# Moving the prefix sums of three routed groups behind the output product, into free columns of its accumulation bank

## The chip, the core and the metric

The kernel runs on one core of a Trainium2 chip. The core has five engines that each follow their own list of instructions and wait for one another through semaphores: TensorE (PE in the profile; its weight loads are PEld), VectorE (DVE), ScalarE (ACT), GpSimd (POOL) and SyncE (SP, which here only starts transfers). TensorE writes its results into PSUM, which has eight banks of 512 fp32 columns; the kernel calls it `ps` and gives bank numbers as its second index. The metric is device microseconds of one execution; lower is better. Three runs of the kernel before are given.

## The reference

The program is one transformer layer on 4 x 1024 tokens of 256 features: cross attention (16 heads of 64, 64 context rows per batch), then a mixture of eight experts with the best two per token, and a shared expert. Cut to what matters:

```python
x = x + xattn(layernorm(x), ctx)                  # q k^T, softmax, v, Wo, bo
xf = layernorm(x).reshape(-1, D)                  # 4096 tokens
scores = softmax(xf @ gate_w.T)                   # 8 experts
_, idx = top_k(scores + gate_b, 2)
rw = zeros((T, E)).at[rows, idx].add(scores[rows, idx])
oe = silu((xf @ w1 + b1) * (xf @ w3 + b3)) @ w2 + b2     # per expert
z = silu((xf @ sw1 + sb1) * (xf @ sw3 + sb3)) @ sw2 + sb2
return x + (sum_e rw * oe + z)
```

The kernel computes the experts only for the tokens that chose them. For that every (token, expert) pair needs a slot, and a slot is the number of tokens ahead of it that chose the same expert: a prefix sum over tokens, which is what the change moves.

## The kernel before, in words

**Tiling.** The 4096 tokens are 32 tiles of 128 (`NT = 32`). Before the tiles run, the weights are folded with the context into `A` (for the scores) and `U` (for the output); each is kept as a high and a low part (`Ah`, `Al`, `Uh`, `Ul`, all in the buffer `AU`), and a product of two split operands takes three matmuls (helper `product`, L1289).

**The tile loop.** It is a software pipeline written out by hand: step `s` of `tile_step` handles tile `s` at its first stage and tiles `s-1` to `s-6` at later ones, on every engine at once. On TensorE a step holds, in this order: scores of tile s-1 (half of them), router logits of tile s-6 (L1335), the other half of the scores, the transposes of the rows of tile s (L1320, into bank 0), the transposes of the probabilities of tile s-3 (L1351, banks 3 and 4), the output product of tile s-4 (24 matmuls of 256 columns into bank 5) and the transposes of the second layer norm's rows of tile s-5 (L1379, called T2 below, into bank 0). VectorE's step holds the row sums and their reciprocals of tile s-2, the copy of the logits of tile s-6 out of bank 0 (L1048), statistics, the score maxima of tile s-1, the low part of the transposed rows of tile s (`xTl`, L1078, read out of bank 0), the low part of the transposed probabilities (L1088), and the residual addition of tile s-4 that gives `x2` (L1101, read out of bank 5) with its statistics (L1103, L1106). GpSimd then computes that tile's reciprocal deviation and its shift `nm2` (L617 to L621), and ScalarE applies them (L779). Each engine works its list in order; there is no scheduler.

**The routed groups.** Tiles 0 to 7, 8 to 15 and 16 to 23 are three early groups (`GROUPS`); the last eight tiles are routed after the loop. A group that ends at tile b is routed on VectorE in six stages, one at the end of each of the steps b+6 to b+11. Stage 4 writes `chosen`, the 0/1 table of choices. In step b+11 (19, 27 and 35) TensorE computes the prefix sums: nine small bf16 matmuls in the helper `ranks` (L1296 and L1299), 72 columns or fewer. VectorE copies the 72 columns to `rank` (L1093), and stage 5 (L1030 to L1034) makes slots of them. GpSimd scatters the records to those slots from the next step on.

**The tail of the loop.** From step 32 on there are no new tiles. ScalarE and VectorE then also split the first experts' weights (`high13` L907 and `low13` L1173, both after the tile's work in a step). Behind the loop VectorE routes the last eight tiles, and TensorE goes through 20 shared units, 71 routed units and 12 shared ones.

**Bank 0.** It holds, one after another within a step, the router logits, the transposed rows of tile s, in steps 19, 27 and 35 the prefix sums, and the transposed rows of T2.

Of the kernel before, what the change touches and what calls it, by code (L numbers as in the profile page):

```python
# [20 lines left out]
def wait(eng, sem, n):  # L21

    if not isinstance(n, int) or n > 0:
        eng.wait_ge(sem, n)


def xattn_moe(nc, x, ctx, Wq, Wk, Wv, Wo, bo, gate_w, gate_b, w1, b1, w3, b3, w2, b2,
              sw1, sb1, sw3, sb3, sw2, sb2, out):
    B, N, D = x.shape
    _, NK, DC = ctx.shape  # L30
# [3 lines left out]
    E, _, H = w1.shape  # L34
    TOP = 2
    T = B * N
    NT = T // P
# [23 lines left out]
    NREST = NT - 24  # L61
    STAGES = 6
# [17 lines left out]
    with stack:  # L80
# [900 lines left out]
        def _(dve):  # L981
# [54 lines left out]
            def tile_step(s, par):  # L1036
# [53 lines left out]
                for g, (a, b) in enumerate(GROUPS):  # L1090
                    if s == b + 6 + STAGES - 1:
                        dve.wait_ge(rank_ok, g + 1)
                        dve.tensor_copy(rank[:, 0:b - a + 1, :].rearrange("p t e -> p (t e)"), ps[:, 0, 0:(b - a + 1) * E]).then_inc(rank_copied, 1)  # L1093
                t = s - 4
                if has(t, NT):
                    p = par
                    wait(dve, O_ok, t + 1)
                    wait(dve, xres_in[p], before(t) + 16)
                    wait(dve, x2_out[p], before(t))
                    wait(dve, xn2_ok, t - 1)  # L1100
                    dve.tensor_tensor(x2[:, p, :], ps[:, 5, 0:D], xres[:, p, :], ALU.add).then_inc(x2_ok, 1)  # L1101
                    wait(dve, x2_ok, t + 1)
                    dve.bn_stats(st2[:, p, :], x2[:, p, :]).then_inc(st2_ok, 1)  # L1103
                    wait(dve, st2_ok, t + 1)
                    wait(dve, nm2_ok, t - 1)
                    dve.bn_aggr(mv2[:, p, :], st2[:, p, :]).then_inc(mv2_ok, 1)  # L1106

# [172 lines left out]
        def _(pe):  # L1280
# [13 lines left out]
            def ranks(bank, chosen, n):  # L1294

                pe.matmul(ps[:, bank, 0:(n + 1) * E], tri[:, :], chosen[:, 0:n + 1, :].rearrange("p t e -> p (t e)"), start=True, stop=False,  # L1296
                          skip_group_check=True)
                for t in range(n):
                    last = pe.matmul(ps[:, bank, (t + 1) * E:(n + 1) * E], ones[:, :],  # L1299
                                     chosen[:, t:t + 1, :].to_broadcast([P, n - t, E]), start=False, stop=(t == n - 1),  # L1300
                                     skip_group_check=True)
                return last

            def tile_step(s, par):
# [48 lines left out]
                for g, (a, b) in enumerate(GROUPS):  # L1353
                    if s == b + 6 + STAGES - 1:
                        pe.wait_ge(chosen_ok, g + 1)
                        pe.wait_ge(xTl_ok, min(s + 1, NT))
                        pe.wait_ge(lg_ok, s - 5)
                        ranks(0, chosen, b - a).then_inc(rank_ok, 1)
                t = s - 4
                if has(t, NT):  # L1360
                    p = par
                    b = t // TPB
                    wait(pe, pTl_ok, 2 * t + 2)
                    wait(pe, x2_ok, t)
                    product(ps[:, 5, 0:D],
                            lambda k, part: (pTh, pTl)[part][:, p, k * P:(k + 1) * P],
                            lambda k, part: (Uh, Ul)[part][:, bass.ds(b, 1), k, :].rearrange("p a d -> p (a d)"),
                            NJ).then_inc(O_ok, 1)
                t = s - 5
                if has(t, NT):  # L1370
# [4 lines left out]
                    for g, (a, b) in enumerate(GROUPS):  # L1375
                        if s == b + 6 + STAGES - 1:
                            pe.wait_ge(rank_copied, g + 1)
# [123 lines left out]
            ranks(7, rest_chosen, NREST).then_inc(rank_ok, 1)  # L1501
# [26 lines left out]
```

## Time and profile before

| | |
|---|---|
| timed runs | 734.46, 738.93, 741.14 us (median 738.93) |
| profiled execution, first to last instruction | 726.6 us |
| around the span, median of the runs less the span | 12.3 us |
| TensorE matmul busy | 670.8 us, 92% |
| VectorE busy | 537.5 us, 74% |
| ScalarE busy | 401.2 us, 55% |
| GpSimd busy | 429.4 us, 59% |
| share of the chain that ended last | PE 67%, DVE 11%, issue 9%, POOL 5%, ACT 4%, DMA 3% |

The profiled execution's whole time is not given apart from its span; the three timed runs stand 7.9 to 14.5 us above it. The chain of waits is followed back from the last instruction, at each step to what released it. "issue" in it is time in which the engine waited for nothing that the profile could name; where an instruction waits for several semaphores of other engines, such a wait can stand there too. The granted clock is that of TensorE: 1.00 is 2.4 GHz and 0.50 is 1.2 GHz.

### The profile page before, as it was taken

What the parts mean: (1) busy time and instruction counts of PE and PEld (TensorE: products, weight loads), DVE (VectorE), ACT (ScalarE), POOL (GpSimd) and SP (SyncE); (2) the same over time, 40 slices, a digit from 0 to 9 for tenths busy, and PEclk for the clock granted to TensorE, in tenths of its full rate; (3) what the DMA queues carried; (4) which work ended last, traced back from release to release, by engine and by line L of the source; (5) the groups of instructions that cost most, each with busy time, mean ns of one, the idle gap of its engine ahead of it and who ended that gap; (6) DMA issues with size and microseconds to landing.
All of it is one profiled execution on the core that took longest, in us unless ns stands there. A gap on an engine that the chain in (4) does not pass through costs nothing.

```text
span 726.6 us, 16827 instructions
## 1 busy us (share of the span) xinstructions
PE 670.8 (92%) x4614; PEld 627.2 (86%) x4615; DVE 537.5 (74%) x1106; ACT 401.2 (55%) x1308; POOL 429.4 (59%) x514
## 2 busy tenths in 40 slices
PE   7996789999999999984799999999999999999976
PEld 6785679998888889874698999999999999999975
DVE  6966588888978888757889766666666666666696
ACT  5975577877767768745544444444444444444432
POOL 4544465454468768665444346677777777775391
PEclk9989899999999999997999999999999999999999
DMA  8301223336526886546731334454444444455594
GB/s 243 82 15 51 80 74 97 100 115 188 164 78 122 201 136 121 138 103 127 126 75 41 82 50 72 74 74 72 72 73 72 72 72 72 72 102 101 146 405 190
DMA packets 77046, 79.03 MB, mean 109 GB/s; under 512 B 21739, under 2 KB 70229, under 8 KB 76981
## 3 DMA queue, kind: packets, MB, share of 16 engines
q1 hardware_dynamic: 56932, 53.66, 28.9%
q0 software_dynamic: 15760, 18.96, 16.0%
q10 hardware_dynamic: 4288, 5.64, 2.3%
q8 instruction: 29, 0.48, 0.3%
q14 instruction: 37, 0.30, 0.2%
HBM read 47.22 MB, written 31.01 MB: 108 GB/s over the span
## 4 chain that ended last, share of the span: by engine, by line
PE 67%; DVE 11%; issue 9%; POOL 5%; ACT 4%; DMA 3%; SPq 0%; DVEq 0%; ACTq 0%; POOLq 0%
PE ps L1289 56%; PE ps L1480 4%; PE ps L1351 3%; PE ps L1472 2%; PE ps L1335 1%; DVE uv L1215 1%; DMA xin<-in_x 1%; DVE hTl L1202 1%; DVE AU L1141 1%; POOL xrow L726 1%; DVE w13l L1173 1%; PE ps L1320 1%; DMA wk_raw<-in_L_xattn_Wk 1%; DMA acc_scratch<-yrow,slots 1%; ACT AU L818 1%
## 5 line engine op out<-in xcount | busy, mean ns | idle before, releaser
L733 POOL DMA_INDIRECT acc_scratch<-yrow,slots x71 | 112.7, 1588 | 75.3 <-ACT yrow L938 57.2
L938 ACT ACTIVATE yrow<-ps,slots 128x256 f32<-128x256 f32 x71 | 33.8, 475 | 147.5 <-PE ps L1289 147.5
L1289 PE MATMUL ps<-AU,pTh 128*128 128x256 f32 x512 | 101.6, 290 | 0.0
L1215 DVE TENSOR_TENSOR uv<-ps,b 128x704 f32<-128x704 f32 x71 | 63.3, 891 | 47.8 <-PE ps L1289 47.8
L1289 PE MATMUL ps<-w13h,uxTh 128*128 x284 | 97.7, 344 | 0.0
L1289 PE MATMUL ps<-AU,xTh 128*128 128x512 f32 x256 | 95.4, 417 | 0.0
L1289 PE MATMUL ps<-w13h,uxTl 128*128 x284 | 91.6, 322 | 0.0
L1289 PE MATMUL ps<-w13l,uxTh 128*128 x284 | 91.3, 322 | 0.0
L676 POOL DMA_INDIRECT slots_scratch<-record,slot x64 | 65.7, 1027 | 42.5 <-DMA slots_scratch<-record,slot 29.3
L726 POOL DMA_INDIRECT xrow<-xn_scratch,slots x71 | 69.8, 984 | 27.2 <-issue 19.8
L1289 PEld LDWEIGHTS ps<-AU,pTh 128*128 128x128 f32 x512 | 82.6, 192 | 0.0
L804 ACT ACTIVATE prob<-ps,nmax 128x64 f32<-128x64 f32 x256 | 76.5, 339 | 4.3 <-DVE nmax L1066 4.3
L628 POOL TENSOR_TENSOR prob<-prob,hinv 128x1024 f32<-128x1024 f32 x32 | 61.0, 1906 | 24.9 <-DVE hinv L1044 24.7
L1289 PE MATMUL ps<-AU,pTl 128*128 128x256 f32 x256 | 72.9, 285 | 0.0
L1289 PE MATMUL ps<-w2h,hTh 128*128 x213 | 63.0, 296 | 0.0
L1289 PE MATMUL ps<-w2l,hTh 128*128 x213 | 60.3, 283 | 0.0
L1289 PE MATMUL ps<-w2h,hTl 128*128 x213 | 60.0, 282 | 0.0
L1218 DVE TENSOR_TENSOR hid<-uv 128x352 f32<-128x352 f32 x103 | 57.3, 556 | 3.5
L804 ACT ACTIVATION_READ_ACCUMULATOR prob<-ps,nmax 128x1 f32 x256 | 59.7, 233 | 0.0
L1197 DVE TENSOR_TENSOR uxTl<-ps,uxTh 128x256 fp32r<-128x256 f32 x71 | 30.1, 424 | 39.5 <-ACT uxTh L957 39.4
L1202 DVE TENSOR_TENSOR hTl<-ps,hTh 128x384 fp32r<-128x384 f32 x103 | 57.2, 556 | 0.4 <-ACT hTh L962 0.4
L1289 PEld LDWEIGHTS ps<-AU,xTh 128*128 128x128 f32 x256 | 48.9, 191 | 8.7
(241 smaller groups left out, 2002.1 us busy)
## 6 DMA issues: line engine op xcount, KB each, us to landing
sums<-acc_scratch SPq DMA_DIRECT2D x16, 512.0 KB, 11.5
w_raw<-in_L_ffn_w SPq DMA_DIRECT2D x16, 352.0 KB, 4.2
xin<-in_x SPq DMA_DIRECT2D x32, 128.0 KB, 2.6
xres<-in_x SPq DMA_DIRECT2D x32, 128.0 KB, 3.0
acc_scratch<-x SPq DMA_DIRECT2D x32, 128.0 KB, 2.1
xn_scratch<-xn SPq DMA_DIRECT2D x32, 128.0 KB, 2.6
xn2T_scratch<-xn2T SPq DMA_DIRECT2D x32, 128.0 KB
xrow<-xn2T_scratch SPq DMA_DIRECT2D x32, 128.0 KB, 2.4
```

The source lines that it names most:

```text
L628: pool.tensor_tensor(heads, heads, hinv[:, p, :].unsqueeze(2).to_broadcast([P, HEADS, NK]), ALU.mult).then_inc(norm_ok, 1)
L676: pool.indirect_dma_start(slots_dram, bass.IndirectOffsetOnAxis(ap=slot[:, k, t:t + 1], axis=0), record[:, t, k, :], None).then_inc(scat_o ...
L726: pool.indirect_dma_start(xrow[:, m, :], None, xn2_dram, bass.IndirectOffsetOnAxis(ap=slots[:, u, 0:1], axis=0)).then_inc(gather_in[m], 16)
L733: pool.indirect_dma_start(acc_dram[u % 2], bass.IndirectOffsetOnAxis(ap=slots[:, u, 0:1], axis=0), yrow[:, m % YRING, :], None, compute_op ...
L804: act.activation(prob[:, p, h * NK:(h + 1) * NK], ps[:, s_bank(p) + h // 8, h % 8 * NK:(h % 8 + 1) * NK], ACT.Exp, bias=nmax[:, p, h - HS: ...
L938: act.activation(yrow[:, y, :], ps[:, 6 + m % 2, 0:D], ACT.Copy, scale=slots[:, bass.ds(u, 1), 1].bitcast(F32)).then_inc(y_ok, 1)
L1197: dve.tensor_tensor(uxTl[:, p, :], xT, f32(uxTh[:, p, :]), ALU.subtract).then_inc(uxTl_ok, 1)
L1202: dve.tensor_tensor(hTl[:, :], ps[:, 5, 0:H3], f32(hTh[:, :]), ALU.subtract).then_inc(hTl_ok, 1)
L1215: dve.tensor_tensor(uv[:, :, :], ps[:, 1 + 2 * p:3 + 2 * p, 0:H], bias, ALU.add).then_inc(bias_ok, 1)
L1218: dve.tensor_tensor(hid[:, p, 0:H], uv[:, 0, :], uv[:, 1, :], ALU.mult).then_inc(z_ok, 1)
L1289: last = pe.matmul(out, stationary(k, a), moving(k, b), start=(k == 0 and i == 0), stop=(k == n - 1 and i == len(PARTS) - 1 and not more))
L1480: last = pe.transpose(ps[:, 5, k * P:(k + 1) * P], hid[:, p, k * P:(k + 1) * P], ident[:, :])
```

## The change

The nine matmuls of a group's prefix sums no longer stand between the transposes of the probabilities and the output product, writing bank 0; they stand between the output product and T2, and write columns 256 to 327 of bank 5, whose columns 0 to 255 hold the output product. Their waits for `xTl_ok` and `lg_ok` (bank 0 read out) go; the wait for `chosen_ok` stays. T2 no longer waits for `rank_copied`; the output product of the next step does. On VectorE the addition that makes `x2` now waits for `rank_ok` as well, and the copy to `rank` stands behind that tile's statistics, not in front of the addition. The prefix sums of the last eight tiles are as they were.

```diff
--- before.py
+++ after.py
@@ -1087,10 +1087,6 @@
                         wait(dve, pTh_ok, 2 * t + h + 1)
                         dve.tensor_tensor(pTl[:, p, cols], ps[:, 3 + h, :], f32(pTh[:, p, cols]),
                                           ALU.subtract).then_inc(pTl_ok, 1)
-                for g, (a, b) in enumerate(GROUPS):
-                    if s == b + 6 + STAGES - 1:
-                        dve.wait_ge(rank_ok, g + 1)
-                        dve.tensor_copy(rank[:, 0:b - a + 1, :].rearrange("p t e -> p (t e)"), ps[:, 0, 0:(b - a + 1) * E]).then_inc(rank_copied, 1)
                 t = s - 4
                 if has(t, NT):
                     p = par
@@ -1098,12 +1094,19 @@
                     wait(dve, xres_in[p], before(t) + 16)
                     wait(dve, x2_out[p], before(t))
                     wait(dve, xn2_ok, t - 1)
+                    for g, (a, b) in enumerate(GROUPS):
+                        if s == b + 6 + STAGES - 1:
+                            dve.wait_ge(rank_ok, g + 1)
                     dve.tensor_tensor(x2[:, p, :], ps[:, 5, 0:D], xres[:, p, :], ALU.add).then_inc(x2_ok, 1)
                     wait(dve, x2_ok, t + 1)
                     dve.bn_stats(st2[:, p, :], x2[:, p, :]).then_inc(st2_ok, 1)
                     wait(dve, st2_ok, t + 1)
                     wait(dve, nm2_ok, t - 1)
                     dve.bn_aggr(mv2[:, p, :], st2[:, p, :]).then_inc(mv2_ok, 1)
+                for g, (a, b) in enumerate(GROUPS):
+                    if s == b + 6 + STAGES - 1:
+                        dve.tensor_copy(rank[:, 0:b - a + 1, :].rearrange("p t e -> p (t e)"),
+                                        ps[:, 5, D:D + (b - a + 1) * E]).then_inc(rank_copied, 1)
 
             dve.wait_ge(zeros_ok, 1)
             for k in (kTh, kTl):
@@ -1291,12 +1294,12 @@
                 return last
 
 
-            def ranks(bank, chosen, n):
-
-                pe.matmul(ps[:, bank, 0:(n + 1) * E], tri[:, :], chosen[:, 0:n + 1, :].rearrange("p t e -> p (t e)"), start=True, stop=False,
+            def ranks(out, chosen, n):
+
+                pe.matmul(out, tri[:, :], chosen[:, 0:n + 1, :].rearrange("p t e -> p (t e)"), start=True, stop=False,
                           skip_group_check=True)
                 for t in range(n):
-                    last = pe.matmul(ps[:, bank, (t + 1) * E:(n + 1) * E], ones[:, :],
+                    last = pe.matmul(out[:, (t + 1) * E:(n + 1) * E], ones[:, :],
                                      chosen[:, t:t + 1, :].to_broadcast([P, n - t, E]), start=False, stop=(t == n - 1),
                                      skip_group_check=True)
                 return last
@@ -1350,31 +1353,29 @@
                             j = h * (NJ // 2) + i
                             last = pe.transpose(ps[:, 3 + h, i * P:(i + 1) * P], prob[:, p, j * P:(j + 1) * P], ident[:, :])
                         last.then_inc(PT_ok, 1)
-                for g, (a, b) in enumerate(GROUPS):
-                    if s == b + 6 + STAGES - 1:
-                        pe.wait_ge(chosen_ok, g + 1)
-                        pe.wait_ge(xTl_ok, min(s + 1, NT))
-                        pe.wait_ge(lg_ok, s - 5)
-                        ranks(0, chosen, b - a).then_inc(rank_ok, 1)
                 t = s - 4
                 if has(t, NT):
                     p = par
                     b = t // TPB
                     wait(pe, pTl_ok, 2 * t + 2)
                     wait(pe, x2_ok, t)
+                    for g, (_, end) in enumerate(GROUPS):
+                        if s == end + 6 + STAGES:
+                            pe.wait_ge(rank_copied, g + 1)
                     product(ps[:, 5, 0:D],
                             lambda k, part: (pTh, pTl)[part][:, p, k * P:(k + 1) * P],
                             lambda k, part: (Uh, Ul)[part][:, bass.ds(b, 1), k, :].rearrange("p a d -> p (a d)"),
                             NJ).then_inc(O_ok, 1)
+                for g, (a, b) in enumerate(GROUPS):
+                    if s == b + 6 + STAGES - 1:
+                        pe.wait_ge(chosen_ok, g + 1)
+                        ranks(ps[:, 5, D:D + (b - a + 1) * E], chosen, b - a).then_inc(rank_ok, 1)
                 t = s - 5
                 if has(t, NT):
                     p = (par + 1) % 2
                     wait(pe, xn2_ok, t + 1)
                     wait(pe, lg_ok, t)
                     wait(pe, xTl_ok, s + 1 if has(s, NT) else NT)
-                    for g, (a, b) in enumerate(GROUPS):
-                        if s == b + 6 + STAGES - 1:
-                            pe.wait_ge(rank_copied, g + 1)
                     for k in range(KD):
                         last = pe.transpose(ps[:, 0, k * P:(k + 1) * P], xn2[:, p, k * P:(k + 1) * P], ident[:, :])
                     last.then_inc(T2_ok, 1)
@@ -1498,7 +1499,7 @@
             for s in range(3):
                 unit_step(s, s)
             pe.wait_ge(chosen_ok, len(GROUPS) + 1)
-            ranks(7, rest_chosen, NREST).then_inc(rank_ok, 1)
+            ranks(ps[:, 7, 0:(NREST + 1) * E], rest_chosen, NREST).then_inc(rank_ok, 1)
             unit_steps(pe, unit_step, begun=3)
```

On TensorE in step 19, before: the transposes of the probabilities, the prefix sums, the first matmul of the output product (which begins at the last row).

```order
L1351 MATMUL ps<-ident,prob 128x128 [waits pTl_ok]
L1351 MATMUL ps<-ident,prob 128x128 x3
L1296 MATMUL ps<-chosen,tri 128x72 [waits lg_ok,xTl_ok,chosen_ok]
L1299 MATMUL ps<-chosen,ones 128x64
L1299 MATMUL ps<-chosen,ones 128x56
L1299 MATMUL ps<-chosen,ones 128x48
L1299 MATMUL ps<-chosen,ones 128x40
L1299 MATMUL ps<-chosen,ones 128x32
L1299 MATMUL ps<-chosen,ones 128x24
L1299 MATMUL ps<-chosen,ones 128x16
L1299 MATMUL ps<-chosen,ones 128x8
L1289 MATMUL ps<-AU,pTh 128x256 [waits x2_ok,pTl_ok]
```

On TensorE in step 19, now: the last matmul of the output product, the prefix sums, T2, and then step 20.

```order
L1292 MATMUL ps<-AU,pTh 128x256
L1299 MATMUL ps<-chosen,tri 128x72 [waits chosen_ok]
L1302 MATMUL ps<-chosen,ones 128x64
L1302 MATMUL ps<-chosen,ones 128x56
L1302 MATMUL ps<-chosen,ones 128x48
L1302 MATMUL ps<-chosen,ones 128x40
L1302 MATMUL ps<-chosen,ones 128x32
L1302 MATMUL ps<-chosen,ones 128x24
L1302 MATMUL ps<-chosen,ones 128x16
L1302 MATMUL ps<-chosen,ones 128x8
L1380 MATMUL ps<-ident,xn 128x128 [waits xTl_ok,lg_ok,xn2_ok]
L1380 MATMUL ps<-ident,xn 128x128
```

The nine matmuls moved past all 24 of the output product and lost two of their three waits; T2 lost its wait for `rank_copied`.

On VectorE in step 19, before: the low part of the transposed probabilities, the copy of the sums, the addition that makes `x2` and its statistics, the first row of stage 5 (numbers at the end of names are left out, so `x`, `st` and `mv` are `x2`, `st2` and `mv2`).

```order
L1088 TENSOR_TENSOR pTl<-ps,pTh 128x512 [waits pTh_ok] x2
L1093 COPY rank<-ps 128x72 [waits rank_ok]
L1101 TENSOR_TENSOR x<-ps,xres 128x256 [waits x2_out_odd,xn2_ok,xres_in_odd,O_ok]
L1103 BN_STATS st<-x 128x6 [waits x2_ok]
L1106 BN_AGGR mv<-st 128x2 [waits nm2_ok,st2_ok]
L1030 TENSOR_TENSOR biased<-rank,carry 128x64 [waits rank_copied]
```

On VectorE in step 19, now.

```order
L1088 TENSOR_TENSOR pTl<-ps,pTh 128x512 [waits pTh_ok] x2
L1100 TENSOR_TENSOR x<-ps,xres 128x256 [waits xn2_ok,x2_out_odd,rank_ok,xres_in_odd,O_ok]
L1102 BN_STATS st<-x 128x6 [waits x2_ok]
L1105 BN_AGGR mv<-st 128x2 [waits nm2_ok,st2_ok]
L1108 COPY rank<-ps 128x72
L1030 TENSOR_TENSOR biased<-rank,carry 128x64 [waits rank_copied]
```

The copy moved past the addition and its two statistics, and `rank_ok` is now among the waits of the addition. The same holds in steps 27 and 35; the lists of ScalarE, GpSimd and SyncE are the same in both kernels.

## Rows read from the trace of the kernel before

**Rows 1.** The page: the span, and busy time of each engine over it.
```profile
span 726.6 us, 16827 instructions
...
PE 670.8 (92%) x4614; PEld 627.2 (86%) x4615; DVE 537.5 (74%) x1106; ACT 401.2 (55%) x1308; POOL 429.4 (59%) x514
```

**Rows 2.** Chain of waits, steps 19, 20, 27: start us, length us, what.
```profile
201.03 0.87 PE ps L1351 x8
...
201.91 1.44 issue
...
210.14 0.32 PE ps L1320 x2
...
264.86 1.40 issue
```

**Rows 3.** TensorE's timeline, steps 18 to 21: start, length, line, operands, [idle before].
```profile
197.22 0.38 PE L1379 MATMUL ps<-ident,xn 128*128 128x128 f32 x2
...
203.34 0.19 PE L1296 MATMUL ps<-chosen,tri 128*128 128x72 bf16 x1 [1.44 <-issue]
...
203.58 0.36 PE L1289 MATMUL ps<-AU,pTh 128*128 128x256 f32 x1
...
206.54 0.38 PE L1379 MATMUL ps<-ident,xn 128*128 128x128 f32 x2
...
214.05 0.38 PE L1379 MATMUL ps<-ident,xn 128*128 128x128 f32 x2
...
221.45 0.38 PE L1379 MATMUL ps<-ident,xn 128*128 128x128 f32 x2
```

**Rows 4.** VectorE's timeline, steps 19 and 20, same columns.
```profile
202.83 0.41 DVE L1078 TENSOR_TENSOR xTl<-ps,xTh 128x256 fp32r<-128x256 f32 x1
...
204.36 0.21 DVE L1093 COPY rank<-ps 128x72 f32<-128x72 f32 x1
...
206.73 0.42 DVE L1101 TENSOR_TENSOR x<-ps,xres 128x256 f32<-128x256 f32 x1 [2.16 <-PE ps L1289]
...
207.66 0.18 DVE L1106 BATCH_NORM_AGGREGATE mv<-st 128x2 f32<-128x6 f32 x1
...
207.75 0.19 DVE L1030 TENSOR_TENSOR biased<-rank,carry 128x64 f32<-128x64 f32 x1
...
209.79 0.10 DVE L1048 COPY logits<-ps 128x8 f32<-128x8 f32 x1
```

**Rows 5.** TensorE's timeline, step 35, same columns.
```profile
319.64 0.61 PE L1335 MATMUL ps<-gateT,xn2T 128*128 128x8 f32 x4 [1.35 <-ACT xn2T L772]
...
320.78 0.19 PE L1296 MATMUL ps<-chosen,tri 128*128 128x72 bf16 x1 [0.53 <-DVE logits L1048]
...
321.02 0.37 PE L1289 MATMUL ps<-AU,pTh 128*128 128x256 f32 x1
...
324.99 0.41 PE L1289 MATMUL ps<-AU,pTh 128*128 128x256 f32 x1
```

**Rows 6.** VectorE's timeline, steps 35 to 37, same columns.
```profile
325.44 0.42 DVE L1101 TENSOR_TENSOR x<-ps,xres 128x256 f32<-128x256 f32 x1 [4.01 <-PE ps L1289]
...
327.62 1.68 DVE L1173 TENSOR_TENSOR w13l<-w_raw,w13h 128x704 fp32r<-128x704 f32 x2
...
332.73 0.17 DVE L1048 COPY logits<-ps 128x8 f32<-128x8 f32 x1 [1.75 <-PE ps L1335]
```

**Rows 7.** GpSimd's timeline, the shift of tiles 30 and 31, same columns.
```profile
320.90 0.27 POOL L621 TENSOR_SCALAR nm<-mv,rs 128x1 f32<-128x1 f32 x1
...
327.71 1.65 POOL L621 TENSOR_SCALAR nm<-mv,rs 128x1 f32<-128x1 f32 x1
```

**Rows 8.** Busy time by stretch, in step 35; the granted clock stands behind POOL.
```profile
323.00:325.00 2.00, 2.00 (x12) 2.00 (x10) 0.00 (x0) 0.17 (x1) 0.93 (x1) 0.50 0.12 33
```

**Rows 9.** Chain of waits, two shared units: start us, length us, what.
```profile
360.06 4.55 PE ps L1289 x21
...
364.93 3.15 PE ps L1289 x21
```

## The prediction, as it stood before the changed kernel had run

> **What bounds the kernel.** I first read the page for the share of each engine: TensorE is busy for 670.8 of 726.6 us [rows 1], so time that it stands still inside the tile loop is the first candidate. Then the chain of waits around the three places that the change touches. In step 19 the transposes of the probabilities run to 201.91 us, and then nothing runs on TensorE for 1.44 us; in step 27 the same hole is 1.40 us [rows 2]. TensorE's timeline puts it just ahead of the first prefix-sum matmul, and shows what a step costs: the transposes T2 of steps 18, 19, 20 and 21 begin at 197.22, 206.54, 214.05 and 221.45 [rows 3]. A plain step is thus 7.40 us (221.45 - 214.05), step 19 is 9.32 and step 20 is 7.51. The profile names no releaser for the hole ("issue"), but VectorE's timeline does: `xTl`, the last reader of bank 0, ends at 202.83 + 0.41 = 203.24, and the sums begin at 203.34 [rows 3, 4]. So the hole is the wait for bank 0, which the change drops.
>
> In step 35 the picture is another. There are no new tiles, `xTl` is long done, and TensorE waits 0.53 us for VectorE's copy of the logits out of the same bank [rows 5]. There the chain runs through VectorE, GpSimd and ScalarE, and TensorE is not the bound.
>
> **Steps 19 and 27.** TensorE goes from the transposes straight into the output product, whose own waits (`pTl` and `x2` of the step before) were over already: the product's first matmul follows the first of the sums by 0.24 us in the row [rows 3], with no idle time between. The hole goes: -1.44 and -1.40. The sums themselves stay, moved, at 203.58 - 203.34 = 0.24 us of TensorE per group. T2 still waits for `xTl`, but comes at 206.54 - 1.44 = 205.10, 1.86 after `xTl` ends at 203.24 [rows 3, 4], so the wait does not come back there. Dropping T2's wait for `rank_copied` is worth nothing: the copy ended at 204.36 + 0.21 = 204.57, before T2 [rows 3, 4].
>
> What is late next is VectorE. Its copy of the sums cost nothing before: it lay in 2.16 us of idle time ahead of the `x2` addition [rows 4]. Now the addition waits for the sums, and the copy stands behind the statistics, where stage 5 waits for it. The addition began 0.19 us after T2 (206.73 - 206.54) and will keep that distance, since both now follow the sums. The copy's price is bounded below by the 0.10 us at which VectorE passes from the aggregation (207.66) to the next instruction (207.75) [rows 4], and above by its own 0.21 plus some 0.04 until the reader starts, 0.25. I take 0.25, because the first reader (L1030) needs its result. Behind it stand stage 5, the row sums, and the copy of the logits at 209.79 + 0.10 = 209.89 [rows 4], for which TensorE's transposes in step 20 wait: they took 0.32 from 210.14 [rows 2], so VectorE was already the last to arrive there and all 0.25 falls on TensorE. Net: 1.44 - 0.25 = 1.19 and 1.40 - 0.25 = 1.15.
>
> The Trainium skill (PSUM — Partial Sum Buffer, "PSUM bank collisions raise a hardware error") says that two engines in one bank are not arbitrated even at different columns, so that the addition must wait for the sums though it reads other columns. No run here shows such an overlap; by a rule of addresses alone the addition could start 0.24 earlier per group, and the sum below would be about 0.7 larger.
>
> **Step 35.** The logits product ends at 319.64 + 0.61 = 320.25; the output product begins at 321.02 [rows 5] and could follow at once: 0.77 earlier. The sums now stand between it and the addition. Their 0.24 is at the full clock; the end of this product ran at a granted clock of 0.50, the 1.2 GHz level [rows 8], reached after TensorE had stood still 1.35 and 0.53 us shortly before [rows 5]. So the sums cost 0.24 to 0.5; I take 0.37, and the addition at 325.44 [rows 6] comes 0.40 earlier.
>
> Behind it lies a second effect. GpSimd's `nm2` of tile 31 took 1.65 us from 327.71 against 0.27 for tile 30 [rows 7]. It began 0.09 us after VectorE's two weight subtractions `w13l` at 327.62 and ended with them (329.36 against 329.30) [rows 6, 7]. In the changed order the copy pushes those subtractions 0.25 us later against the statistics, while `nm2` hangs on the statistics alone: it then begins 0.16 ahead of them, not 0.09 behind, and should take its 0.27. That is 1.65 - 0.27 = 1.38 us, and `nm2` is on the way to the last logits (ScalarE, T2, logits). The Trainium skill (SBUF — State Buffer, "Who interferes with whom") states this as a rule: a VectorE instruction with two SBUF inputs and a GpSimd instruction that reads SBUF share a port pair, and the second one to issue waits for the whole of the first. By that rule, the trace agrees with 1.65 against 0.27. VectorE itself allows the gain: it stood idle for 1.75 us before those last logits [rows 6], and loses only the 0.25. Step 35 gives 0.40 + 1.38 = 1.78.
>
> **The sum.** 1.19 + 1.15 + 1.78 = 4.1 us off the span of 726.6, which would be 722.5. What follows (the last group's routing, 103 expert units) hangs on these steps, so I let all of it shift. The profiled execution's whole time is not given; the median of the runs, 738.93, lies 12.3 above its span, and I keep that distance: 738.93 - 4.1 = **734.8 us**, 0.6% less.
>
> **The rivals.**
>
> *The port still closes.* If `nm2` again comes second, it ends with the subtractions, which come 0.40 - 0.25 = 0.15 earlier: step 35 gives 0.15 instead of 1.78, the sum is 2.5 and the time 736.4. For it: 0.16 us decide, and the price of the copy was bounded by 0.10 to 0.25; at 0.10 the order of the two is nearly a tie. Against it: the reader does need the copy's end.
>
> *The clock holds in step 35.* Had the product run at the full clock, its 24 matmuls would take 2.96 as in step 19 (203.58 to 206.54) instead of the some 4.2 from 321.02 to 325.20 (324.99 and one more of 0.21, half of its 0.41) [rows 3, 5]; the gain grows by about 1.2 to 1.3 and the time is 733.5. The product then starts with one idle stretch fewer behind it, which speaks for it; that TensorE is still short of work there speaks against it.
>
> *The gain is taken back before the end*, by a transfer or by GpSimd's scatters, which do not start earlier just because TensorE does: the time is 738.9, no change. The profile's TensorE-bound stretches behind the loop speak against it.
>
> *Slower: the clock falls again where TensorE is the bound.* After the loop TensorE waits on VectorE for some units and then runs without a hole; in the first such unit 21 matmuls took 4.55 us, and 3.15 a little later [rows 9], so one unit at 1.2 GHz costs 1.4. Shifting everything by some us can lengthen or shorten that fall. One more unit at half clock leaves a gain of 2.7; at three more (4.2) the gain is gone; five more give 738.93 - 4.1 + 7.0 = 741.8. For it: the fall is there in the trace. Against it: it lasted for about one unit with the same waits in front of it.
>
> **How the numbers follow.** Forecast (734.8) 0.42; port closes (736.4) 0.2; clock holds (733.5) 0.15; taken back (738.9) 0.13; slower (741.8) 0.1. The three runs before lie 6.7 us apart, so a change of under 1% (7.4 us) can hardly be told from none here. The range takes in the first four cases and about 3 us of scatter below the lowest: 730.5 to 739.5. Faster by over 1% (below 731.5) needs the best case and a lucky median: 0.08. Slower by over 1% (above 746.3) needs the clock to fall for eight units more: 0.04. Within 1%: 0.88.
>
> **What would show it.** In the changed profile: no idle time between the transposes of the probabilities and the output product in steps 19 and 27, and T2 to T2 of about 7.9 and 7.8 us (9.32 and 7.51 before, less 1.44, plus 0.25); the `x2` addition about 0.2 us after T2 begins; the wait of step 20's transposes for the logits grown by some 0.25; `nm2` of tile 31 at 0.27 with the weight subtractions behind it; the last logits' copy about 4 us earlier than 332.73. The prediction is wrong if a hole of over 1 us turns up ahead of T2 in steps 19 or 27, if step 20 grows by more than the hole shrank, or if the end of the shared units moves by less than the loop's end did.

## The result, and the profile after

The changed kernel takes 729.01 us (median of 22 runs, 721.20 to 737.63), the kernel before 734.36 beside it (22 runs, 730.96 to 741.14). The ratio of the comparison is 0.9897 with a 95% interval of 0.9872 to 0.9922, some 7.6 us less. It leaves out runs that lie over 1.5% above the fastest of their own kernel, and five of the changed kernel's 22 fell to that; the medians of all 22 stand at 0.9927, 5.35 us. The time lies 5.8 us below the 734.8 that I forecast and below the whole range (730.5 to 739.5).

The page of the changed kernel; its second row answers to [rows 1], the third is the chain's share by engine:

```profile
span 729.3 us, 16821 instructions
...
PE 670.6 (92%) x4614; PEld 626.5 (86%) x4615; DVE 539.4 (74%) x1106; ACT 401.3 (55%) x1308; POOL 429.7 (59%) x514
...
PE 27%; issue 25%; POOL 16%; DMA 13%; SPq 7%; DVE 7%; ACT 5%; POOLq 0%; ACTq 0%; DVEq 0%
```

The work of each engine is what it was. The span is 2.7 us longer than that of the kernel before, though the median is shorter: one profiled execution against one is not the comparison. The chain now runs through GpSimd and transfers; why stands below. First the places that the change touches. TensorE's timeline, steps 18 to 21 (start, length, line, operands, [idle before]; L1380 is T2, L1302 the sums, L1323 the transposes of the rows, L1354 those of the probabilities, L1292 the output product), against [rows 3]:

```profile
194.94 0.38 PE L1380 MATMUL ps<-ident,xn 128*128 128x128 f32 x2
...
198.59 1.04 PE L1354 MATMUL ps<-ident,prob 128*128 128x128 f32 x8
199.39 0.36 PE L1292 MATMUL ps<-AU,pTh 128*128 128x256 f32 x1
...
202.39 0.35 PE L1302 MATMUL ps<-chosen,ones 128*128 128x64 bf16 x8
202.60 0.42 PE L1380 MATMUL ps<-ident,xn 128*128 128x128 f32 x2
...
206.47 0.41 PE L1323 MATMUL ps<-ident,xn 128*128 128x128 f32 x2 [0.22 <-ACT xn L757]
...
210.47 0.38 PE L1380 MATMUL ps<-ident,xn 128*128 128x128 f32 x2
...
217.88 0.38 PE L1380 MATMUL ps<-ident,xn 128*128 128x128 f32 x2
```

Step 19 takes 7.66 us (202.60 - 194.94), step 20 7.87 and step 21 7.41. The hole of 1.44 us is gone: the product begins at 199.39, even before the modelled end of the transposes at 198.59 + 1.04 = 199.63. No other hole stands ahead of T2. VectorE's timeline beside it, against [rows 4]:

```profile
200.56 0.41 DVE L1078 TENSOR_TENSOR xTl<-ps,xTh 128x256 fp32r<-128x256 f32 x1
...
202.88 0.43 DVE L1100 TENSOR_TENSOR x<-ps,xres 128x256 f32<-128x256 f32 x1 [0.72 <-PE ps L1302]
...
203.80 0.18 DVE L1105 BATCH_NORM_AGGREGATE mv<-st 128x2 f32<-128x6 f32 x1
203.90 0.20 DVE L1108 COPY rank<-ps 128x72 f32<-128x72 f32 x1
204.14 0.23 DVE L1030 TENSOR_TENSOR biased<-rank,carry 128x64 f32<-128x64 f32 x1
...
206.21 0.10 DVE L1048 COPY logits<-ps 128x8 f32<-128x8 f32 x1
```

The addition of `x2` follows the sums by the wait that was added, 0.28 us after T2 begins (0.19 before), and the copy costs 0.24 until its reader starts. The copy of the logits stands 3.33 us behind the addition (3.06 before). 0.09 + 0.27 = 0.36, and step 20 is longer by that much (7.51 to 7.87), since the transposes of its rows begin 0.16 us after that copy in both kernels (206.47 after 206.31; 210.05 after 209.89). The profile puts their idle 0.22 down to ScalarE's `xn`; but the `xn` that began at 205.80 is the next tile's, and that of tile 20 was done in step 19.

Step 35 on four engines: TensorE (L1338 is the logits product), VectorE, GpSimd, ScalarE, against [rows 5 to 7]:

```profile
319.13 0.61 PE L1338 MATMUL ps<-gateT,xn2T 128*128 128x8 f32 x4 [1.36 <-ACT xn2T L772]
319.60 0.37 PE L1292 MATMUL ps<-AU,pTh 128*128 128x256 f32 x1
...
324.30 0.42 PE L1380 MATMUL ps<-ident,xn 128*128 128x128 f32 x2
...
328.89 0.66 PE L1380 MATMUL ps<-ident,xn 128*128 128x128 f32 x2 [3.09 <-issue]
...
324.58 0.43 DVE L1100 TENSOR_TENSOR x<-ps,xres 128x256 f32<-128x256 f32 x1 [4.45 <-PE ps L1302]
...
327.03 1.69 DVE L1176 TENSOR_TENSOR w13l<-w_raw,w13h 128x704 fp32r<-128x704 f32 x2
328.63 0.16 DVE L1048 COPY logits<-ps 128x8 f32<-128x8 f32 x1
...
331.08 0.17 DVE L1048 COPY logits<-ps 128x8 f32<-128x8 f32 x1 [0.69 <-PE ps L1338]
...
326.71 0.27 POOL L621 TENSOR_SCALAR nm<-mv,rs 128x1 f32<-128x1 f32 x1
...
327.01 0.60 ACT L779 ACTIVATE xn<-x,nm,rs 128x256 f32<-128x256 f32 x1 [1.87 <-POOL nm L621]
```

Counted from the logits product of tile 29, the first in each list, the addition comes 0.35 us earlier (5.45 after it; 5.80 before), the end of `nm2` 1.87 (7.85; 9.72), but the last logits' copy only 1.14 (11.95; 13.09). Between the two stands T2 of step 36. ScalarE's rows are ready at 327.61, yet T2 begins at 328.89, just after VectorE's copy of tile 30's logits has ended (328.79). That copy had nothing to wait for but its place: it stands behind two weight subtractions (`low13`, L1176), 1.69 us together. The profile calls the wait "issue".

Before, the order of the two was the other way round, and behind T2 stood one more wait. Of before (VectorE's copy of tile 30's logits, then ScalarE's rows, T2, ScalarE's copy of what T2 wrote, the last logits product):

```profile
329.22 0.15 DVE L1048 COPY logits<-ps 128x8 f32<-128x8 f32 x1
329.39 0.60 ACT L779 ACTIVATE xn<-x,nm,rs 128x256 f32<-128x256 f32 x1 [3.14 <-POOL nm L621]
330.04 0.69 PE L1379 MATMUL ps<-ident,xn 128*128 128x128 f32 x2 [3.13 <-ACT xn L779]
331.25 0.36 ACT L772 ACTIVATE xn2T<-ps 128x256 f32<-128x256 f32 x1
331.67 1.02 PE L1335 MATMUL ps<-gateT,xn2T 128*128 128x8 f32 x4 [0.94 <-ACT xn2T L772]
```

and of the changed kernel:

```profile
329.59 0.38 ACT L772 ACTIVATE xn2T<-ps 128x256 f32<-128x256 f32 x1 [0.62 <-PE ps L1380]
330.03 1.02 PE L1338 MATMUL ps<-gateT,xn2T 128*128 128x8 f32 x4 [0.47 <-ACT xn2T L772]
```

ScalarE's copy stands behind its own split of weights (`high13`, L907), which ran from 329.89 to 331.34 before and from 327.52 to 328.97 now. So the copy began 1.21 us after T2 before and begins 0.70 after it now: 0.5 us that the earlier `nm2` gains behind T2.

Then the units. In this execution the first routed unit waited for its gather (TensorE L1473; GpSimd L676 scatters, L726 gathers):

```profile
411.62 0.44 PE L1473 MATMUL ps<-ident,xrow 128*128 128x128 f32 x2 [3.54 <-DMA xrow<-xn_scratch,slots]
...
401.31 1.28 POOL L676 DMA_INDIRECT slots_scratch<-record,slot  x1 [0.30 <-issue]
...
408.58 1.00 POOL L726 DMA_INDIRECT xrow<-xn_scratch,slots  x1 [5.98 <-DMA slots<-slots_scratch]
```

The last scatter left at 401.3, against 394.6 in the execution of before, so TensorE's earlier end of the loop was waited away here. That made this execution's chain run through the scatters. It took 731.09 us, 2.1 more than its kernel's median.

### The profile page after: what moved, and what is told of

It is laid out like the page before. It is cut to its first block, busy times and chain, and to the rows that moved or that the text cites. A ratio compares the mean times of both kernels' runs of the same rounds, so it can differ in the third digit from the quotient of the medians.

```text
span 729.3 us, 16821 instructions
## 1 busy us (share of the span) xinstructions
PE 670.6 (92%) x4614; PEld 626.5 (86%) x4615; DVE 539.4 (74%) x1106; ACT 401.3 (55%) x1308; POOL 429.7 (59%) x514
## 4 chain that ended last, share of the span: by engine, by line
PE 27%; issue 25%; POOL 16%; DMA 13%; SPq 7%; DVE 7%; ACT 5%; POOLq 0%; ACTq 0%; DVEq 0%
PE ps L1292 21%; DMA slots_scratch<-record,slot 8%; POOL xrow L726 7%; SPq L549 4%; SPq L550 3%; DMA xin<-in_x 3%; POOL acc_scratch L733 2%; PE ps L1354 2%; POOL slots_scratch L676 2%; PE ps L1338 1%; POOL prob L628 1%; DVE AU L1144 1%; ACT prob L804 1%; POOL rs L619 1%; DMA wk_raw<-in_L_xattn_Wk 1%
## 5 line engine op out<-in xcount | busy, mean ns | idle before, releaser
L1292 PE MATMUL ps<-AU,pTh 128*128 128x256 f32 x512 | 101.8, 291 | 0.0
L676 POOL DMA_INDIRECT slots_scratch<-record,slot x64 | 67.2, 1049 | 53.6 <-DMA slots_scratch<-record,slot 41.1
L1292 PE MATMUL ps<-w13h,uxTh 128*128 x284 | 97.7, 344 | 0.0
L1292 PE MATMUL ps<-AU,xTh 128*128 128x512 f32 x256 | 95.4, 417 | 0.0
L1292 PE MATMUL ps<-w13h,uxTl 128*128 x284 | 91.6, 322 | 0.0
L1292 PE MATMUL ps<-w13l,uxTh 128*128 x284 | 91.3, 321 | 0.0
L726 POOL DMA_INDIRECT xrow<-xn_scratch,slots x71 | 69.8, 984 | 27.6 <-issue 20.1
L1292 PEld LDWEIGHTS ps<-AU,pTh 128*128 128x128 f32 x512 | 82.9, 192 | 0.0
L1292 PE MATMUL ps<-AU,pTl 128*128 128x256 f32 x256 | 73.0, 285 | 0.0
L1292 PE MATMUL ps<-w2h,hTh 128*128 x213 | 63.1, 296 | 0.0
L1292 PE MATMUL ps<-w2l,hTh 128*128 x213 | 60.2, 283 | 0.0
L1292 PE MATMUL ps<-w2h,hTl 128*128 x213 | 60.0, 281 | 0.0
L1292 PEld LDWEIGHTS ps<-AU,xTh 128*128 128x128 f32 x256 | 48.9, 191 | 8.6
```

Source lines behind the costliest of these rows:

```text
L676: pool.indirect_dma_start(slots_dram, bass.IndirectOffsetOnAxis(ap=slot[:, k, t:t + 1], axis=0), record[:, t, k, :], None).then_inc(scat_o ...
L726: pool.indirect_dma_start(xrow[:, m, :], None, xn2_dram, bass.IndirectOffsetOnAxis(ap=slots[:, u, 0:1], axis=0)).then_inc(gather_in[m], 16)
L1292: last = pe.matmul(out, stationary(k, a), moving(k, b), start=(k == 0 and i == 0), stop=(k == n - 1 and i == len(PARTS) - 1 and not more))
```

## The experiments

My theory: the gain is that of the holes in steps 19, 27 and 35, some 4 us. Rivals: the gain lies in the scatters and gathers, which the executions above show late or early; or the port effect on `nm2` carries it. The runs stand beside runs of the kernel before on the same chip, three chips in all; there the kernel before took 723.6 to 723.9 us.

**The kernel before once more** (e1), unedited.

> The kernel before once more, unchanged, for a second profile. Its first profile had a span of 726.6 us, while its runs have a median of 734.4. Theory (scatters): the missing 6 us lie behind the tile loop, in the time until the first routed unit's rows are gathered, so the loop ends at about the same time (the last logits at 332.7 +- 1) and the first routed unit waits for its gather by some us. Rival (loop): the loop itself is longer in a typical run, the last logits come later than 335, and the holes ahead of the prefix sums or others in the loop are larger than 1.4 us.

721.93 us; holes of 1.40 and 1.75; steps 19 and 20 take 9.28 and 7.52; the last scatter left at 394.0, the first gather at 399.9, and no unit waited for it. The clock stayed at 1.00 in step 35, where it had fallen [rows 8]. Steps 35 and 36 took 10.87 us instead of 12.13: a fall of the clock there costs 1.26, on the kernel before alone. Neither what I expected nor its rival came; the last logits' copy stood at 329.1, earlier than the first execution's 332.73. What made the timed runs of the first comparison so long did not show.

**The waits put back** (e2):

```diff
                     for g, (_, end) in enumerate(GROUPS):
+                        if s == end + 6 + STAGES - 1:
+                            pe.wait_ge(xTl_ok, min(s + 1, NT))
+                            pe.wait_ge(lg_ok, s - 5)
                         if s == end + 6 + STAGES:
                             pe.wait_ge(rank_copied, g + 1)
```

> The changed kernel with the dropped waits put back: in steps 19, 27 and 35 TensorE waits for xTl and the logits' copy ahead of the output product; the sums stay in bank 5 behind the product, and VectorE's copy behind the statistics. Theory (holes): the gain is the hole ahead of the product, so it goes: ratio to before 0.997 to 1.003, with holes of 1.4 us in the profile. Rival (order): the gain comes from the later copy (the shift nm2 of tile 31 at 0.27 instead of 1.65 us) and the free bank 0: ratio 0.990 to 0.994.

724.53 against 723.87 us, ratio 1.001 (0.9987 to 1.0033). The whole gain is gone. TensorE's timeline, at the output product of steps 19, 27 and 35:

```profile
201.03 0.36 PE L1292 MATMUL ps<-AU,pTh 128*128 128x256 f32 x1 [1.59 <-DVE xTl L1078]
...
264.51 0.36 PE L1292 MATMUL ps<-AU,pTh 128*128 128x256 f32 x1 [1.56 <-DVE xTl L1078]
...
319.32 0.36 PE L1292 MATMUL ps<-AU,pTh 128*128 128x256 f32 x1 [0.52 <-DVE logits L1048]
```

The three holes are back, now with the releaser that I had read out of VectorE's timeline. `nm2` of tile 31 stays at 0.27 us in this run, so the early `nm2` does not carry the gain by itself. What it is worth alone the time can't say: steps 19, 20, 27 and 28 take 0.98 us more than in the kernel before (34.63 against 33.65), while from T2 of step 34 to the last logits' copy it is 0.72 less than in e3, where the clock fell as well (14.34 against 15.06).

**Six scatters in flight, before and changed** (e3, e4): `FLIGHT = 3` becomes 6; to have semaphores for it, three that are raised once are counted on `zeros_ok`.

```diff
-    FLIGHT = 3
+    FLIGHT = 6
```

> The kernel before with six record scatters in flight instead of three. Theory (scatters): the scatters' chain of waits behind the loop bounds the first gather in a typical run: 3 to 7 us faster than before (ratio 0.990 to 0.996), the last record scatter starts well before 394. Rival (loop): the first gather has slack, as in the first profile, where it landed some 7 us before it was needed: ratio 0.998 to 1.002.

> The changed kernel with six record scatters in flight. Theory (scatters): with the scatters off the path only the loop's own gain is left between this and the kernel before with six in flight, 3 to 4.5 us (0.4 to 0.6%). Rival (loop): the difference between the two stays at the 7.6 us (1.0%) measured with three in flight.

The kernel before: 724.81 us, ratio 1.0008 (0.9985 to 1.0031), though its last scatter leaves at 379.4 and its first gather at 388.8, 11 us earlier. The changed one: 719.45, ratio 0.994 (0.9912 to 0.9968), with the last scatter at 372.3. So scatters and gathers did not bound the kernel before on that chip, and a gain of 5.4 us between e3 and e4 is there without them. The changed kernel with three in flight was not run on that chip; on the two others it took 719.26 (e5) and 718.43 (e9), no more than e4.

**The change again** (e5), and by groups (e6, e7): a table `MOVED` names the groups whose sums go to bank 5; the others keep the old place.

```diff
+    MOVED = (0, 1)      # e6; (2,) in e7
...
-                        if s == b + 6 + STAGES - 1:
+                        if s == b + 6 + STAGES - 1 and g in MOVED:
```

> The changed kernel once more, beside the kernel before on the same chip. Theory (sum of the loop): the traces give 1.3 us for each of steps 19 with 20 and 27 with 28, and 1.1 for steps 35 with 36, 3.7 us in all: ratio 0.995 (0.993 to 0.997). Rival (more than the loop): something outside these steps gives as much again, as the first comparison's 0.9897 says: ratio 0.988 to 0.992.

> Only the first two groups' sums are moved; the third group stays as it was. Theory (sum of the loop): 2.6 us, ratio 0.9964 (0.994 to 0.998); steps 19, 20, 27 and 28 as in the changed kernel (7.66, 7.86), step 35 with its 0.53 us wait and nm2 of tile 31 at 1.65. Rival (tail): the larger part comes from the third group, where a chain through four engines runs: ratio 0.997 to 1.000.

> Only the third group's sums are moved. Theory (sum of the loop): 1.1 us, ratio 0.9985 (0.996 to 1.001); nm2 of tile 31 at 0.27 and T2 of step 36 waiting for the copy of tile 30's logits. Rival (tail): 2.5 us or more, ratio below 0.9965.

All against 723.6 us, the differences by the ratio: the change 719.26, ratio 0.9937 (0.9912 to 0.9962), -4.6 us; groups 1 and 2 alone 721.8, 0.9963 (0.994 to 0.9986), -2.7; group 3 alone 722.54, 0.9977 (0.9947 to 1.0006), -1.7, not certain in sign. The pieces add to 4.4. By the plain medians the three are 4.3, 1.8 and 1.1, so how far the pieces add up is no surer than the intervals. Groups 1 and 2 give the 2.6 of their steps in the trace (16.83 and 16.82 to 15.52 and 15.53). In e7 T2 of step 36 stands behind 2.96 us of "issue" as in the change.

**ScalarE's group exponential at the end of the step** (e8). A hole that the change leaves alone: in steps 15, 23 and 31, 8.18 us each, ScalarE begins with the exponential of a group's scores and waits 0.79 us for VectorE there.

```diff
             def begin_step(s, par):
+                tile_step(s, par)
                 for g, (a, b) in enumerate(GROUPS):
                     if s == b + 6 + 1:
                         act.wait_ge(rt_sub, g + 1)
                         act.activation(score[:, 0:b - a, :], marked[:, 0, 0:b - a, :], ACT.Exp).then_inc(rt_exp, 1)
-                tile_step(s, par)
```

> The changed kernel, and ScalarE's exponential of a group's scores moved from the front of its steps 15, 23 and 31 to their end. In the traces these three steps take 8.18 us against 7.41, since ScalarE waits there for VectorE's routing before it copies T2's rows, for which the router product waits. Theory: the three waits of 0.5 us and the steps' growth go, 0.7 x 3 = 2.1 us beyond the change, ratio 0.992 (0.990 to 0.994). Rival: VectorE's next routing stage then waits for the exponential instead, and the steps that follow grow by as much: ratio as in the changed kernel alone.

718.25 us, ratio to before 0.9909 (0.9873 to 0.9944): the lowest ratio of all, though its interval overlaps that of the change. Steps 15, 23 and 31 take 7.41, 7.42 and 7.41, so 2.3 us leave the loop; 1.0 of it shows in the medians.

**The missed wait** (e9 to e11). e9 is the change again on a third chip, as base. e10 takes `low13` of the first three experts from behind steps 35 to 37 to the shared units 18 to 20; e11 adds the edit of e8.

```diff
-                if s >= 35:
-                    low13(s - 35)
...
-                if isinstance(s, int) and 5 + E <= s < 5 + E + E - 3:
-                    low13(s - 5 - E + 3)
+                if isinstance(s, int) and 5 + E <= s < 5 + E + E:
+                    low13((s - 5 - E + 3) % E)
```

> The changed kernel, unedited, once more, as the base of the three runs beside it. If the gain belongs to the kernels alone, the ratio lies near that of the second comparison (0.9937, some 4.5 us less than the kernel before). If the gain depends on the chip, it lies elsewhere, nearer to the 0.9897 of the first.

> The change, and the low parts of the first three experts' first weights (low13) no longer behind steps 35 to 37 on VectorE but in the shared units 18 to 20. Theory: the transposes T2 of step 36 wait for the copy of tile 30's logits, which stands behind low13(0) on VectorE. Then T2 of step 36 comes 1.0 to 1.3 us earlier against T2 of step 35 (4.59 to about 3.4), the first shared unit starts 1 to 3.5 us earlier, and the time is 1 to 3 us below the change; up to 1.6 us of it may be lost in the units 18 to 20. Rival: T2 of step 36 waits for ScalarE's normed rows (xn2), which hang on GpSimd's nm2. Then step 36 stays at 4.59 and the time within 0.5 us of the change.

> The edit of the low parts and ScalarE's group exponential at the end of steps 15, 23 and 31 together. If the two gains add, 3 x 0.77 = 2.3 us below the run with the low parts alone, and steps 15, 23 and 31 at 7.4. If TensorE then waits for a transfer or for GpSimd's scatters ahead of the first routed unit, the gain stops there: an idle stretch of TensorE ahead of the first routed unit shows it.

e9: 718.43 against 723.93 us, ratio 0.9927 (0.99 to 0.9953). e10: 725.03, ratio 1.0009 (0.9985 to 1.0034). From e10's timelines (lines shifted by two), T2 of step 36, the product at which TensorE stands just ahead of the first routed unit, the copy of tile 30's logits, and the last two subtractions on VectorE:

```profile
324.24 0.64 PE L1378 MATMUL ps<-ident,xn 128*128 128x128 f32 x2 [1.85 <-ACT xn L779]
...
411.39 0.55 PE L1290 MATMUL ps<-ws2h,hTh 128*128 128x256 f32 x1 [4.21 <-issue]
...
323.60 0.16 DVE L1048 COPY logits<-ps 128x8 f32<-128x8 f32 x1
...
408.59 1.69 DVE L1174 TENSOR_TENSOR w13l<-w_raw,w13h 128x704 fp32r<-128x704 f32 x2
```

The first half of what I expected came: the logits' copy no longer stands behind the subtractions, T2 comes 3.36 us after that of step 35 (4.58 in e9), and its releaser is ScalarE, which I had taken for it all along. Counted from T2 of step 34, T2 of step 36 is 1.23 us ahead of e9 (8.77 against 10.00), and the last logits' copy 0.75 (11.45 against 12.20), since ScalarE's copy behind T2 stands behind its weights again, 1.21 us after T2; to the first shared unit, with no subtractions between, the loop is 2.2 us ahead (21.14 against 23.38). But the time is 6.6 us longer. Before the first routed unit TensorE needs all low parts, the last pair of them ends on VectorE at 410.28, and TensorE stands still for 4.21 us until 411.39 (a wait that e9 does not have; what fills the last 1.11 of it is not shown). Behind it the granted clock was 0.50 (410 to 416), and units 18 to 20 take 17.4 us instead of 10.6. I had allowed 1.6 for that. e11 stands at 722.44, ratio 0.9982 (0.996 to 1.0004): 2.6 below e10, so the exponential's gain adds, and the same 4.21 us stand ahead of its routed units. The place for these subtractions is neither here nor there; another one wasn't tried.

**The copy in front of the addition** (e12): the change, with the copy to `rank` ahead of `x2`.

```diff
+                            dve.tensor_copy(rank[:, 0:b - a + 1, :].rearrange("p t e -> p (t e)"),
+                                            ps[:, 5, D:D + (b - a + 1) * E]).then_inc(rank_copied, 1)
                     dve.tensor_tensor(x2[:, p, :], ps[:, 5, 0:D], xres[:, p, :], ALU.add).then_inc(x2_ok, 1)
```

> The change, with the copy of the sums in front of the x2 addition, not behind that tile's statistics. By the prediction's terms: x2 0.2 to 0.25 us later against the sums, the logits' copy of steps 20 and 28 as in the change (the copy stands ahead of it either way), and in step 35 nm2 of tile 31 comes behind the weight subtractions again (1.65 us, not 0.27), which would give back 1.38 us. By the theory that T2 of step 36 waits for tile 30's logits and not for nm2, of those 1.38 us at most 0.3 reach T2 of step 36: 4.6 to 4.9 us after T2 of step 35, against 4.59.

718.65 us in one execution, too few for an interval. VectorE's rows in step 35, GpSimd's `nm2` and T2 of step 36:

```profile
318.38 0.23 DVE L1100 COPY rank<-ps 128x72 f32<-128x72 f32 x1 [2.97 <-PE ps L1300]
318.53 0.41 DVE L1102 TENSOR_TENSOR x<-ps,xres 128x256 f32<-128x256 f32 x1
...
320.70 1.69 DVE L1174 TENSOR_TENSOR w13l<-w_raw,w13h 128x704 fp32r<-128x704 f32 x2
...
320.79 1.65 POOL L621 TENSOR_SCALAR nm<-mv,rs 128x1 f32<-128x1 f32 x1
...
323.12 0.69 PE L1378 MATMUL ps<-ident,xn 128*128 128x128 f32 x2 [3.51 <-ACT xn L779]
```

`nm2` begins 0.09 us behind the subtractions again and takes 1.65 again: the rival of the port that still closes, brought about here. T2 of step 36 comes 5.01 us after that of step 35 instead of 4.58, so of its 1.38 us 0.43 reach T2, a little more than the 0.3 that I allowed. Against that, steps 20 and 28 take 7.73 instead of 7.86. I had expected no difference there: the copy costs 0.15 us in front of the addition (318.38 to 318.53), less than the 0.24 it costs where the next instruction reads what it wrote.

## Why the prediction missed, step by step

Two steps failed: the base to which the gain was added, and the part of step 35 that hangs on `nm2`.

**Steps 19 and 27: right in kind, 0.1 short each.** Forecast 1.19 and 1.15; measured 1.30 (16.83 to 15.53 for steps 19 and 20) and 1.27 to 1.31 (16.82 to 15.51 to 15.55 in e4, e5 and e9; in the first changed execution a scatter that waited for its transfer hid part of it). The hole was worth more than its idle 1.44: step 19 fell by 1.66, to a plain step of 7.41 and the sums' 0.25, for without a hole the product also begins 0.24 before the modelled end of the transposes. Step 20 rose by 0.36, not 0.25, as shown above. The addition waits for the sums, as the Trainium skill (PSUM — Partial Sum Buffer, "PSUM bank collisions raise a hardware error") asks for two engines in one bank; it stands 0.28 us behind T2's start, and no run here let the two overlap.

**Step 35: the step that failed is "nm2 is on the way to the last logits".** Its two parts came: the addition 0.35 us earlier (forecast 0.40; 0.57 and 0.59 where the clock is alike, e1 and e9, e3 and e5), `nm2` from 1.65 to 0.27, beginning 0.32 ahead of the subtractions (forecast 0.16). The Trainium skill (SBUF — State Buffer, "Who interferes with whom") has the second one to issue wait for the whole of the first; 0.27 in the change and 1.65 in e12, with the subtractions 0.09 ahead, agree, with one addition: 1.65 us spans both subtractions, which ran back to back, and not the first alone. But T2 also waits for the logits of tile 30 to have left bank 0, and that copy stands behind the same subtractions on VectorE. I looked for whoever ended last and didn't ask who ended second: before, the copy was done some 0.6 us ahead of ScalarE's rows (329.37 and 329.99). So of the 1.38 only 0.29 reached T2 (4.60 us behind the addition before, 4.31 now), and 0.50 more came behind T2, at ScalarE's copy, which I had not looked at: 0.35 + 0.29 + 0.50 = 1.14 at the last logits in the first executions, and 1.35 (e1 and e9) and 1.38 (e3 and e5) where the clock is alike, not 1.78. e10 shows the cause at T2: without the subtractions in front of the copy T2 comes 1.22 earlier.

**The sum: 4.1 forecast.** With like clocks the three give 1.3 + 1.3 + 1.4 = 4.0 at the last logits (3.7 with the 1.14 of the first executions). At the first shared unit step 35 has also given 1.4 (T2 of step 34 to that unit: 26.25 in e3 and 24.87 in e5, with a fallen clock; 24.80 in e1 and 23.38 in e9, without). From there to the first routed unit it is 65.67 and 65.78 us in e1 and e3, 65.71 and 65.70 in e9 and e5, so the gain goes on whole. That 4.0 lies so near 4.1 is luck in part: steps 19 and 27 gave some 0.25 more than forecast, step 35 0.4 less. The same-chip comparisons measure 4.6 (e5), 5.3 (e9) and, between e3 and e4, 5.4 us by the medians; the intervals of e5 (2.7 to 6.4) and e9 (3.4 to 7.2) hold both 4.0 and 4.1.

**The base: wrong, and the largest part of the miss.** The median of three runs, 738.93, is 4.6 us above that of 22, 734.36; of the 5.8 us between 734.8 and 729.01 that is most. The other 1.2 are the gain, 5.35 by the medians and not 4.1. The 12.3 us above the span that I kept as a fixed distance weren't one: span and time of one execution are 729.3 and 731.09 for the changed kernel, 720.2 and 721.93 in e1, 1.8 and 1.7 apart. With that distance the profiled execution of before would have taken some 728.4, quicker than any of the 22 timed (730.96 the fastest). Why the three runs lay so high (all above the median of the 22) isn't shown; to hang a span on their median was the error. The range, which I widened by 3 us of scatter below the lowest case, would have had to hold an error of the base of that size.

**The rivals.** The port didn't close (0.27). In e12, where it does, the last logits' copy comes 0.9 us later than in e9 (13.11 against 12.20 from T2 of step 34), not the 1.6 that I gave it. The clock held in step 35 in e1 and e8 to e12, and fell in the first executions of both kernels and in e2 to e7: either kernel does both, and it is worth 1.3 (e1 against the first) to 1.5 (11.49 in e5, 10.00 in e9), for which I had 1.2 to 1.3, but it isn't the change's doing. Taken back: in the changed kernel's own profiled execution TensorE waited 3.5 us for the gather; the medians still lie 5.35 apart. Slower by a falling clock in the units: not in these traces. The fall of [rows 9] is there in e1 too (0.50 from 352 to 354), without a loss up to the first routed unit (65.67 above); the traces of the changed kernel (the first, e4, e5, e9) have none between 342 us and that unit.

**What stays open.** The first comparison gives 0.9872 to 0.9922, and e5's interval meets it only from 0.9912 on; the medians of all 22, 5.35 us apart, lie within e5's interval. Whether the kernel before there lost more to late loads, gathers or the clock than the changed one wasn't shown, and no trace of one of its slower runs exists.

## What to carry to other kernels

When a hole is removed, list every wait of the instruction that ran behind it and date each by its own engine: the second-latest is the new bound, and it may stand behind unrelated work on a third engine. Then do the same for each instruction behind it: here ScalarE, behind T2, gave back part of what VectorE had taken. A term that depends on the order of two instructions is worth only what the next-latest wait leaves of it. And don't add a profiled span's distance to a median of three: compare like with like, and let the range hold the error of the base as well as that of the change.

## What I had not expected of the hardware

The kernel before took 734.36 us in the first comparison and 723.6 to 723.9 on the three chips of the experiments: 1.5%, more than the whole change. The clock can fall with the same idle time ahead of it or stay. The changed kernel's TensorE stood still for 1.36 us ahead of the product of step 35 both in its first execution and in e9; a window of that product in the first (busy time of PE, PEld, DVE, ACT and POOL, then the granted clock):

```profile
321.00:322.00 1.00, 1.00 (x6) 1.00 (x6) 0.00 (x0) 1.00 (x3) 0.91 (x1) 0.50 0.40 136
```

and one in e9:

```profile
316.00:317.00 1.00, 1.00 (x10) 1.00 (x10) 0.00 (x0) 1.00 (x2) 0.74 (x1) 1.00 0.41 136
```

0.50 is 1.2 GHz, 1.00 is 2.4 GHz: 6 matmul records in a microsecond against 10.
